# Causal attention of heads of 64: the sum of a rotation's two products moves from GpSimd to VectorE, at the front of the next period

### What is the reference?

```python
L, H, NH, NKV, HD = (4, 128, 16, 4, 64)

def _rot_half(x):
    h = x.shape[-1] // 2
    return jnp.concatenate([-x[..., h:], x[..., :h]], axis=-1)

def _attention(x, wq, wk, wv, wo, cos, sin, causal_bias):
    b, s, _ = x.shape                                   # 4, 512
    q = (x @ wq).reshape(b, s, NH, HD).transpose(0, 2, 1, 3)
    k = (x @ wk).reshape(b, s, NKV, HD).transpose(0, 2, 1, 3)
    v = (x @ wv).reshape(b, s, NKV, HD).transpose(0, 2, 1, 3)
    q = q * c + _rot_half(q) * sn
    k = k * c + _rot_half(k) * sn
    rep = NH // NKV
    k = jnp.repeat(k, rep, axis=1)
    v = jnp.repeat(v, rep, axis=1)
    scores = jnp.einsum('bhqd,bhkd->bhqk', q, k) / jnp.sqrt(jnp.asarray(HD, x.dtype))
    scores = scores + causal_bias
    attn = jax.nn.softmax(scores, axis=-1)
    out = jnp.einsum('bhqk,bhkd->bhqd', attn, v)
    out = out.transpose(0, 2, 1, 3).reshape(b, s, NH * HD)
    return out @ wo
```

### Which lines change?

The addition of the two products is taken out of GpSimd's `turn` and made by VectorE, in a new function `add_turned`. In the steady state VectorE makes it at the front of a period, ahead of the four maxima: the second query tile's at `at == 1` of its own step, the key's at `at == 2` and the first query tile's at `at == 3` of the step before. GpSimd keeps the multiplication by the sine, at its old place in its order.

```diff
@@ gpsimd, turn(i, n)
                 pool.wait_ge(s["turned_" + what], 64 * (n + 1))
                 nc.gpsimd.tensor_tensor(turned(i), turned(i), table(1 if i == 0 else 3), ALU.mult)\
                     .then_inc(s["sin_" + what], 1)
-                pool.wait_ge(s["sin_" + what], n + 1)
-                pool.wait_ge(s["cos_" + what], n + 1)
-                if n >= 2:
-                    pool.wait_ge(s["s_ready"], 2 * (PAIRS * (n - 2) + (4 if i == 1 else 8)))
-                nc.gpsimd.tensor_tensor(kT(n) if i == 0 else qT(n, i - 1), by_cos(i), turned(i), ALU.add)\
-                    .then_inc(s[what + "_done"], 1)
@@ vector
+            def add_turned(i, n):
+                what = KINDS[i]
+                dve.wait_ge(s["cos_" + what], n + 1)
+                dve.wait_ge(s["sin_" + what], n + 1)
+                nc.vector.tensor_tensor(kT(n) if i == 0 else qT(n, i - 1), by_cos(i), turned(i), ALU.add)\
+                    .then_inc(s[what + "_done"], 1)
+
...
             for i in range(3):
                 take_cos(i, 0)
+            for i in range(3):
+                add_turned(i, 0)
             for d in order:
+                step, at = divmod(d, 4)
+                if d < PERIODS and step and at == 1:
+                    add_turned(2, step)
+                if at >= 2 and step + 1 < GQ_STEPS:
+                    add_turned(at - 2, step + 1)
                 if d < PERIODS:
                     for u in range(4 * d, 4 * d + 4):
                         maximum(u)
```

### Where does the old version spend its time?

The page is one execution under the profiler, slowest core; times in us unless marked ns, Lnnn a source line. Parts: engine busy times, 40 slices in busy tenths (PEclk is TensorE's granted clock), DMA queues, the critical chain, the costliest instruction groups (busy, mean ns, idle before and its releaser), DMA issues. The chain is left out here.

```text
span 4754.3 us, 71622 instructions
## 1 busy us (share of the span) xinstructions
PE 3872.9 (81%) x22038; PEld 2283.4 (48%) x22038; DVE 2878.1 (61%) x5941; ACT 2276.1 (48%) x5164; POOL 1706.4 (36%) x1765
## 2 busy tenths in 40 slices
PE   4899688996889968899686767758869979788796
PEld 2455464555645556455572333332247723266232
DVE  3677576775767757577574555543346567456684
ACT  1555455554555545555453242341134446477464
POOL 0788227882278822788220000001112201122111
PEclk7999898998999989899898989979989979799797
DMA  0111111111111111111112212111100000011000
GB/s 35 47 37 36 41 73 46 36 37 42 73 47 36 36 42 73 45 37 37 42 73 83 69 35 80 65 51 37 37 28 1 1 28 6 14 74 49 17 7 14
DMA packets 85869, 198.03 MB, mean 42 GB/s; under 512 B 28704, under 2 KB 32544, under 8 KB 74656
## 3 DMA queue, kind: packets, MB, share of 16 engines
q1 hardware_dynamic: 85536, 194.02, 12.8%
HBM read 126.45 MB, written 1.97 MB: 27 GB/s over the span
## 5 line engine op out<-in xcount | busy, mean ns | idle before, releaser
L1187 POOL TENSOR_TENSOR x<-x,tmp 128x512 f32<-128x512 f32 x200 | 269.0, 1345 | 1685.3 <-DVE tmp L1176 924.0
L481 POOL TENSOR_TENSOR by_head<-by_head,small 128x128 f32<-128x128 f32 (+3 forms) x1024 | 781.0, 795 | 208.8 <-DVE small L510 208.8
L438 ACT ACTIVATE by_head<-psum,small 128x128 f32<-128x128 f32 (+3 forms) x1024 | 536.3, 535 | 633.9 <-DVE small L506 633.9
L1028 PE MATMUL psum<-h_parts,w_parts 128*128 128x512 f32 x2016 | 521.7, 400 | 80.1 <-DVE w_parts L1120 80.1
L506 DVE TENSOR_REDUCE small<-psum 128x1 f32<-128x128 f32 (+3 forms) x1024 | 430.6, 483 | 204.0 <-PE psum L363 203.0
L1028 PEld LDWEIGHTS psum<-h_parts,w_parts 128*128 128x128 f32 x2016 | 391.0, 194 | 167.2 <-DVE w_parts L1120 83.2
L373 PE MATMUL psum<-const,by_head 128*128 128x128 f32 x2560 | 382.7, 276 | 97.8 <-ACT gates L445 66.9
L373 PEld LDWEIGHTS psum<-const,by_head 128*128 128x128 f32 x2560 | 278.4, 141 | 285.0 <-issue 241.6
L1104 ACT ACTIVATE tmp<-psum 128x512 f32<-128x512 f32 x320 | 191.6, 599 | 455.5 <-PE psum L1028 232.2
L1028 PE MATMUL psum<-parts,w_parts 128*128 128x512 f32 x1248 | 350.2, 400 | 56.3 <-DVE parts L1125 54.5
L1156 DVE TENSOR_TENSOR tmp<-tmp,psum 128x512 f32<-128x512 f32 x320 | 219.3, 685 | 277.2 <-ACT tmp L1104 269.2
(11 more groups left out here) (244 smaller groups left out, 6992.6 us busy)
## 6 DMA issues: line engine op xcount, KB each, us to landing
gates<-gates_by_expert SPq DMA_DIRECT2D x53, 1024.0 KB, 5.5
tmp<-tmp SPq DMA_DIRECT2D x768, 64.0 KB, 2.0
gates<-l1a_decays_dram SPq DMA_DIRECT2D x20, 1024.0 KB, 4.9
w<-l0f_experts_dram SPq DMA_DIRECT2D x36, 384.0 KB, 3.0
w<-l1a_attn_dram SPq DMA_DIRECT2D x22, 384.0 KB, 3.3
w<-l0f_attn_dram SPq DMA_DIRECT2D x4, 1408.0 KB, 6.2
hb<-h SPq DMA_DIRECT2D x22, 256.0 KB, 3.6
h<-x SPq DMA_DIRECT2D x20, 256.0 KB, 2.3
```

The source lines that it names most:

```text
L438: nc.scalar.activation(probs(u), s_bank(u), ACT.Exp, bias=neg_max(u), accum_out=row_sum(u))\
L481: nc.gpsimd.tensor_tensor(probs(u), probs(u), row_inv(u).to_broadcast([P, width(u // 2)]), ALU.mult)\
L1028: ins = nc.tensor.matmul(bank, w_part(a, slot, name, f), values(b), start=first and i == 0, stop=last and i == 2)
L1187: nc.gpsimd.tensor_tensor(acc, acc, part(c), ALU.add).then_inc(s["acc_done"], 1)
```

### What were the times without the change?

| what | value |
|---|---|
| time, median of 3 runs | 4742.36 us (4738.89 to 4750.62) |
| the profiled execution: its time, its span | 4756.3 us, 4754.3 us |
| busy over the whole span: PE, DVE, ACT, POOL | 81%, 61%, 48%, 36% |
| the touched stage, 200 to 400 us: PE, DVE, ACT, POOL busy | 186.7, 144.7, 112.3, 171.3 us of 200 |
| granted clock of TensorE there | 1.00 |

### What was expected?

TensorE set the pace before; a new loop of maxima, reciprocals, normalisations, sine product and addition would set three of four periods. 3.4 us over about 60 steps gave 204 us, or 4946, less some slack: 4940 us, between 4850 and 5000.

### What happened to the run time?

Change in run time: +5.0%.

The changed kernel took 4982.9 us (4974.5 to 4991.3, 4 runs) against 4745.7 us (4738.9 to 4750.6, 4 runs): 237 us more, a ratio of 1.0501 with a 95% interval of 1.0477 to 1.0525. The profiled execution took 4974.5 us, its span is 4972.7 us.

What follows compares the result with a forecast made beforehand.

Steps and rivals of the forecast that it cites:

- That the idle time of VectorE would not hold the addition: VectorE ahead of the maxima: its 0.92 us gap could hold the 0.7 to 1.05 us addition, but the operand comes too late.
- That freeing GpSimd would gain nothing: GpSimd, losing a 1.3 us addition in three of four periods: not the limit, as it waited 2.36 us for reciprocals.
- The lengths of the periods: Loop from maxima to maxima: 7.1 us for `at` 0 and 1, 6.7 for `at` 2, 5.4 for the fourth.
- The fourth period: Period without an addition behind it: 5.4 us estimated, as TensorE has got its projections done while it waited.
- The sum: Whole stage: step of 26.3 us instead of 22.9, 3.4 us over about 60 steps, 204 us in all.
- The loss of a step: Four periods of the stage: 26.3 us instead of 22.9, so 3.4 us more.
- slack of TensorE: TensorE's slack may catch some of the added time, so 4940 us was said instead of 4946.
- The opposite case: Additions vanish in VectorE's gaps, TensorE loses its GpSimd waits, about 15 us: 4727 us; chance of faster by over 0.3%: 0.05.

### Why the time rose by 5%, and where the prediction was right or off

**The main cause.** VectorE was told to add two products ahead of its four maxima, and the second product, GpSimd's sine product, stands in GpSimd's order behind the four normalisations of the period just gone. These need that period's reciprocals, which need its maxima. So each such period can be no shorter than maxima, reciprocals, normalisations, sine product and addition in a row: 1.83 + 3.2 + 1.26 + 0.11 + 0.61, about 7.0 us. Before, the maxima waited only for TensorE's masks, every 5.5 to 5.7 us in most steps, and GpSimd's addition held nothing up. Measured periods are 6.97, 6.97 and 6.52 us for 5.52, 5.69 and 5.55 (the third has shorter normalisations). Two runs show that it is the late operand: with the sine product moved ahead of the normalisations, and the additions left at the front, the kernel took 4787 us, and with the additions moved behind the reciprocals 4784 us, where the changed kernel took 4983 and the one before 4743. And with only the wait put in, and the addition left on GpSimd, it took 4844 us: the wait alone is worth 101 us, and the addition standing behind it most of the rest.

**That the idle time of VectorE would not hold the addition: right.** The prediction said that VectorE's gap could hold the addition but that the operand comes too late. In the kernel before, VectorE had a gap of 0.92 us ahead of the maxima, and the addition takes 0.69 us. The gap was at the right place but closed at 307.78 us, when the maxima started, and the sine product ended only at 308.52. Once the operand was early, most of the loss was gone.

**That freeing GpSimd would gain nothing: right.** Its busy time fell from 1706 to 1464 us and its idle time ahead of the normalisations, waiting for reciprocals, rose from 208.8 to 681.3 us. TensorE had hardly waited for it: 2.0 us ahead of the transposes in 200 us.

**The lengths of the periods: right to 0.2 us.** Foretold were 7.1, 7.1, 6.7 and 5.4 us, measured 6.97, 6.97, 6.52 and 5.56. The addition was put at 0.8 us, between its lengths alone and beside GpSimd. It took 0.69, as GpSimd stood idle when it ran. The fourth period was to shrink to 5.4, as TensorE would have its projections done; it did not (5.57 us before).

**The sum: 204 us foretold, 237 measured, by the number of steps and a cost that had no term.** The loss of a step was taken as 3.4 us, over about 60 steps. Over the four traced layers it was 227 us, 3.5 us for each of the 64 steps. Some 16 us of that are a slower TensorE clock in short stretches, for which the sum had no term; without it the mean loss is 3.3 us. So the loss of a step was right, partly by luck: it was taken from a mean step of 22.9 us that mixes two kinds. An ordinary step was 22.33 us and lost 3.7; one with values, 24.66 us, lost 2.5. Counting 60 steps instead of 64 left out some 14 us. The remaining 10 us, 237 less 227, are within what the runs vary. The prediction had also taken a few microseconds off for slack of TensorE that would catch some of the wait. In ordinary steps none was caught: with the wait alone, three of their four periods grew to the full length of the loop. Only the steps with values lost less. The time of 4983 us lies within the stated 4850 to 5000.

**The opposite case, additions that vanish in VectorE's gaps, about 4727 us: did not come, and did not with an early operand either.** With the wait taken away, in both ways, about 1% of loss stayed (41 and 44 us). In the run with the additions behind the reciprocals the trace shows VectorE without a gap between its last reciprocal and the next maxima in the second and fourth periods, 5.93 us for 5.69 and 5.57, which makes 27 us over four layers. In the other the sine product waited for the DMA that swaps the rows, and the normalisations behind it started later, by 1 us in one period read. These remainders were read from traces and not tested by runs of their own.

The page "SBUF — State Buffer" of the Trainium skill, section "Who interferes with whom", says that a VectorE instruction with two SBUF inputs contends with a GpSimd instruction that reads SBUF. The traces here agree. In the run with the early sine product, the same addition that took 0.69 us with GpSimd idle took a median of 1.06 us beside the normalisations. With the additions behind the reciprocals, 96 of 180 took 0.69 us even beside them, and the normalisations were lengthened instead.

### What carries over to other kernels?

An idle gap on an engine can take an operation only if its last operand is there when the gap opens. Look up where in its producer's fixed order the operand is made, and what that producer waits for. If that chain comes back to the work behind the gap, the move closes a loop, and its length, summed from the rows, is the new period where it is longer than the present one. Placing the wait off the front, or making the operand earlier, takes it away, but the engine that took over the work may then set the end of some of the periods: look at each period and not at the mean (VectorE was 72% busy in this stage before, 82% with the additions behind the reciprocals, and yet without a gap ahead of the maxima in two periods of four).

### What did the runs show of the hardware?

GpSimd and VectorE lengthened each other. In the kernel before, GpSimd's four normalisations of a period took 2.75 us with no VectorE product of two SBUF tiles beside them (76 times), and 3.20 with one (168 of 180 times). With two, in the run with the additions behind the reciprocals, they took 3.66 (92 of 116 times). So it was 0.45 us for each, mostly. The other groups got off with one piece less. In the twelve of the kernel before, the VectorE product began within the last 0.8 us and was the one lengthened, to 1.35 us at most. GpSimd's sine product of 1.26 us took 1.72 at its longest. VectorE's cosine product took 0.69 us with GpSimd idle and up to 1.71 beside it.

TensorE's granted clock, 1.00 in all four layers of this stage before, fell to 0.50 for short stretches in the changed kernel. The first layer has nine. Each began within 1.5 us of the end of one of TensorE's sixteen waits of 2.0 to 3.0 us for a copy of ScalarE's. The other seven such waits were followed by none, nor were the fourteen waits of 1.4 to 1.8 us. So a wait of that length does not decide it alone, and what else does is not shown here. The changed kernel's timeline and the table of its windows (columns: stretch, length, busy us and count of PE, PEld, DVE, ACT, POOL, then granted clock, DMA share, GB/s) at the end of the first layer:

```profile
550.89 1.94 PE L373 MATMUL psum<-const,by_head 128*128 128x128 f32 x8 [2.42 <-ACT gates L445]
```

```profile
552.00:554.00 2.00, 2.00 (x16) 1.67 (x16) 0.77 (x2) 0.58 (x1) 1.70 (x3) 0.50 0.00 0
```

Here the clock was at the lower of its two levels, 1.2 GHz, and the eight transposes that take 1.06 us took 1.94. That period was 7.13 us, where the same period before was 5.57, though no addition stands ahead of its end; a few others were longer by 0.2 us, one by 1.4. Added up, the slower clock cost about 4 us in each layer, some 16 us in four. That the new waits brought it is read from their order in the trace. The run with the wait alone agrees: TensorE's waits for the copy were mostly 1.3 to 1.5 us there, and the clock fell once a layer, behind the one wait of 2.33 us.
